# Value projections ahead of the first shift, first maxima in banks 5, 6 and 2, and value copies between the first exponentials

**Trace summary.** How to read it: one execution, slowest core, us unless ns; L and a number is a source line. 1 busy time by engine, 2 the same in 40 slices (tenths; PEclk the granted TensorE clock), 3 DMA queues, 4 the chain that set the end, 5 groups by cost and what they waited for, 6 DMA issues and landing times.

```text
span 104.0 us, 2599 instructions; the slowest of 8 cores (103.1 to 104.0 us)
## 1 busy us (share of the span) xinstructions
PE 90.5 (87%) x989; PEld 61.8 (59%) x991; DVE 69.9 (67%) x209; ACT 58.3 (56%) x140; POOL 13.5 (13%) x32
## 2 busy tenths in 40 slices
PE   5998989999999898862999798999869999899831
PEld 2667446997896575541455575666547667567620
DVE  1437984895579598680987989968799789204040
ACT  4225464630254583799635668556455777787510
POOL 7200000002900000028960000300000000000000
PEclk9999999999999999997559999999999999999997
DMA  2899952999300599894499950000000000000000
GB/s 66 152 282 284 288 198 28 270 197 261 96 23 9 180 252 222 215 208 109 120 210 237 214 115 0 0 6 0 6 0 0 0 6 0 17 0 3 6 0 11
DMA packets 4696, 11.16 MB, mean 107 GB/s; under 512 B 1065, under 2 KB 1321, under 8 KB 4684
## 3 DMA queue, kind: packets, MB, share of 16 engines
q1 hardware_dynamic: 4684, 10.99, 41.9%
HBM read 6.31 MB, written 0.07 MB: 61 GB/s over the span
## 4 chain that ended last, share of the span: by engine, by line
PE 64%; DVE 19%; ACT 9%; issue 5%; ACTq 0%; DVEq 0%
PE bank L616 11%; PE bank L670 10%; PE bank L648 7%; PE bank L398 6%; DVE mx L1131 5%; PE bank L441 3%; ACT vs L776 3%; PE bank L433 3%; PE bank L418 3%; PE bank L689 2%; DVE st L918 2%; PE bank L680 2%; PE bank L543 2%; DVE rsum L1149 2%; PE bank L478 2%
## 5 line engine op out<-in xcount | busy, mean ns | idle before, releaser
L1131 DVE TENSOR_REDUCE mx<-bank 112x1 f32<-112x500 f32 x48 | 30.1, 672 | 7.4 <-PE bank L616 7.4
L616 PE MATMUL bank<-kst,qblk 98*128 98x500 bf16 x48 | 18.1, 416 | 5.1 <-ACT vs L776 2.7
L648 PE MATMUL bank<-qblk,kst 98*128 98x112 bf16 x192 | 16.7, 213 | 0.4 <-ACT pf L871 0.2
L648 PEld LDWEIGHTS bank<-qblk,kst 98*128 98x128 bf16 x192 | 13.0, 99 | 6.0 <-ACT qblk L727 0.6
L871 ACT ACTIVATE pd<-bank 125x448 f32<-125x448 f32 x20 | 10.6, 544 | 7.4 <-PE bank L648 7.2
L616 PEld LDWEIGHTS bank<-kst,qblk 98*128 98x128 bf16 x48 | 4.7, 104 | 11.0 <-issue 6.7
L871 ACT ACTIVATE P0T<-bank 125x448 f32<-125x448 f32 x15 | 7.9, 546 | 3.2 <-PE bank L648 3.2
L398 PE MATMUL bank<-warm 128*128 128x512 bf16 x18 | 7.6, 537 | 1.4 <-DVE warm L946 1.2
L1149 DVE RECIPROCAL rsum<-bank 128x112 f32<-128x112 f32 x4 | 3.4, 853 | 7.9 <-PE bank L680 7.9
L776 ACT ACTIVATE vs<-bank,rstd 125x128 f32<-125x128 f32 x24 | 6.8, 370 | 3.3 <-PE bank L441 3.3
L670 PE MATMUL bank<-pd,vs 125*32 125x112 f32 x160 | 7.6, 265 | 0.0
(11 more groups left out here) (201 smaller groups left out, 158.8 us busy)
## 6 DMA issues: line engine op xcount, KB each, us to landing
kst<-kpc SPq DMA_DIRECT2D x24, 187.5 KB, 3.6
rB<-r_scr SPq DMA_DIRECT2D x2, 750.0 KB, 6.8
ctxn<-ctx SPq DMA_DIRECT2D x6, 224.0 KB
pd<-D SPq DMA_DIRECT2D x1, 513.5 KB, 5.0
pe<-E SPq DMA_DIRECT2D x1, 512.0 KB, 9.9
pd<-D SPq DMA_DIRECT2D x1, 449.5 KB, 6.6
pf<-F SPq DMA_DIRECT2D x1, 449.5 KB, 8.0
pc<-C SPq DMA_DIRECT2D x1, 448.0 KB, 7.4
```

The lines of the kernel that those rows point to most:

```text
L616: mm(bank[maxima_bank(n)][:, 0:CH], qblk[:, b, w, :], kst[b][:, w, c * CH:(c + 1) * CH], start=True, stop=True).then_inc(sem("a_full"), 1)
L648: last = mm(scB[n % 2][:, j * W2:(j + 1) * W2], kst[b][:, w, t * KP:t * KP + KW], qblk[:, b, w, 0:W2], start=True, stop=True)
L1131: v.tensor_reduce(mx[:, n // NC, n % NC:n % NC + 1], bank[maxima_bank(n)][0:W2, 0:CH], AX.X, ALU.max).then_inc(sem("a_free"), 1)
```

**Starting point.**

- time of the kernel before: 105.71 us, median of 3 (105.65 to 105.94)
- the profiled execution: 105.88 us
- its span, slowest core: 104.0 us (cores: 103.1 to 104.0)
- PE busy: 90.5 us, 87%
- PE weight load: 61.8 us, 59%
- DVE busy: 69.9 us, 67%
- ACT busy: 58.3 us, 56%
- POOL busy: 13.5 us, 13%
- chain that ended last: PE 64%, DVE 19%, ACT 9%, issue 5%

**Task.**

```python
def _L0_xcond_ref(x, anchor, ctx, ...):            # first layer
    nx = _layer_norm(x, ln_gamma, ln_beta)
    weights = softmax((nx @ Wq) @ (ctx @ Wk).T * H ** -0.5)
    combined = concatenate([nx, weights @ (ctx @ Wv), anchor])
    router_probs = softmax(combined @ router_W + router_b)
    h = silu(einsum('btc,ecr->bter', combined, e_w1) + e_b1)
    routed = sum((einsum('bter,erh->bteh', h, e_w2) + e_b2) * router_probs[..., None], axis=-2)
    g = sigmoid(silu(combined @ gate_w1 + gate_b1) @ gate_w2 + gate_b2)
    return x + g * (routed @ out_w + out_b)

def _L1_xcond_ref(x_q, ctx, t_vec, ...):           # second layer, x_q is the first one's output
    xq  = _ada_ln(x_q, t_vec, Wss_q, bss_q)        # (1 + scale) * normalised + shift
    xkv = _ada_ln(ctx, t_vec, Wss_kv, bss_kv)
    q = (xq @ Wq + bq)                             # 16 heads of 8
    k, v = split(xkv @ Wkv + bkv)
    attn = softmax(q @ k.T / sqrt(8))              # per head, over 1500 context rows
    return x_q + (attn @ v) @ Wp + bp
```

**Modification.** Four things change together.

- Value projections: batch 0's third one comes before the queries are spread over the slots, and batch 1's three come before the first maximum, after the second one, and after the seventh; before, one stood there and two in the loop. ScalarE copies the second and third out after the exponentials of units 1 and 4.
- Banks: the first 18 maxima use banks 5, 6 and 2 in turn (before: the first 12 used 2, 3, 5 and 6), and the third projection of batch 1 has bank 3.
- Filler products: `idle(1)`, a product of zeros into bank 7, before each of the maxima 3 to 6; one instead of two before the first shift and before the second layer norm.
- Order of smaller steps: the Newton steps and the transposition of batch 1's deviations earlier, the parts of batch 0's keys on ScalarE and VectorE in another order, GpSimd's last two key parts of batch 1 behind the first shift, and the copies of batch 1's keys in another order.

```diff
--- before.py
+++ after.py
@@ -62,9 +62,10 @@
 FIRST = 2 * NC + 2
 LEAD = 2
 SECOND = (14, 18)
-MAXIMA_5 = HW * NC
-MAXIMA_6 = 2 * MAXIMA_5
+MAXIMA_5 = 3 * HW * NC // 2
+MAXIMA_6 = 2 * HW * NC
 COPY_AT = 2
+VALUES_AT = {1: 1, 4: 2}
 TAIL = 12
 HV = NF * H + E
 
@@ -91,16 +92,16 @@
 R_AT, R_W = columns(("blocks", NF * Q // 2), ("one", Q), ("router_b", E), ("expert_b2", H))
 
 
-BESIDE = sorted([(2 * c, 0, "v1_", c) for c in range(1, NC)] + [(7, 1, "yc", 0)]
+BESIDE = sorted([(7, 1, "yc", 0)]
                 + [(SETS[k][3] - LEAD, 4, "m", k) for k in range(1, len(SETS))]
                 + [(KT * g + KT + after, stage, name, g) for g in range(GROUPS)
                    for after, stage, name in ((5, 2, "sum"), (9, 5, "y"))])
 
 
 TURNS = (["Wqk", "bT"] + [f"cT{b}_{c}" for c in range(NC) for b in range(B)] + ["rT0", "ss", "kvc", "wc0"]
-         + ["k0_0", "k0_1", "rT1", "k0_2", "wc1", "k1_0", "k1_1", "v1_0", "m0"]
+         + ["k0_0", "rT1", "k0_1", "k0_2", "wc1", "k1_0", "k1_1", "v1_0", "v1_1", "m0"]
          + ["yc" if name == "yc" else f"{name}{k}" for _, _, name, k in BESIDE])
-APART = {"k1_2": 2, "v0_0": 5, "v0_1": 6, "v0_2": 3}
+APART = {"k1_2": 2, "v0_0": 5, "v0_1": 6, "v0_2": 3, "v1_2": 3}
 
 
 def beside(n):
@@ -115,7 +116,9 @@
 
 def maxima_bank(n):
 
-    ring = (2, 3, 5, 6) if n < MAXIMA_5 else (2, 3, 6) if n < MAXIMA_6 else (2, 3)
+    if n < MAXIMA_5:
+        return (5, 6, 2)[n % 3]
+    ring = (3, 6, 2) if n < MAXIMA_6 else (3, 2)
     return ring[n % len(ring)]
 
 
@@ -303,10 +306,14 @@
                     sp.dma_start(kst[b][slot:SLOTS:len(K_PART), lo:hi, 0:S],
                                  kpc[b][16 * lo:16 * hi, part, :]).then_inc(sem(f"k_copied{b}_{half}"), 16)
 
-            for b in range(B):
-                for half in range(2):
-                    for part in range(3):
-                        copy_keys(b, half, part)
+            for half in range(2):
+                for part in range(3):
+                    copy_keys(0, half, part)
+            for half in range(2):
+                for part in range(2):
+                    copy_keys(1, half, part)
+            for half in range(2):
+                copy_keys(1, half, 2)
             for b in range(B):
                 sp.wait_ge(*been_read(f"y{2 * b + 1}"))
                 sp.dma_start(out[:, b * T:b * T + T], yT[:, b * T:b * T + T]).then_inc(sem("stored"), 16)
@@ -346,15 +353,17 @@
                 at = slice(c * CH, (c + 1) * CH)
                 pool.wait_ge(sem(f"k{b}_whole"), c + 1)
                 pool.wait_ge(sem(f"kpart{b}_0"), c + 1)
-                g.tensor_tensor(kr[b][:, at], kr[b][:, at], kpc[b][:, 0, at], ALU.subtract).then_inc(sem(f"k{b}_rest"), 1)
-
-            for c in range(NC):
-                rest(1, c)
-                if c:
-                    third_part(1, c - 1)
-            third_part(1, NC - 1)
+                g.tensor_tensor(kr[b][:, at], kr[b][:, at], kpc[b][:, 0, at], ALU.subtract).then_inc(rest_of(b, c)[0], 1)
+
             pool.wait_ge(sem("loaded_G"), 16)
             g.tensor_copy(selS[:, :].rearrange("k (w x) -> k w x", x=VW), pg[:, G_AT["sums"]].unsqueeze(2).broadcast_to((128, HW, VW))).then_inc(sem("selS_ready"), 1)
+            rest(1, 0)
+            rest(1, 1)
+            third_part(1, 0)
+            rest(1, 2)
+            pool.wait_ge(sem("nm_ready"), 1)
+            third_part(1, 1)
+            third_part(1, 2)
             pool.wait_ge(sem("x1_ready"), 1)
             pool.wait_ge(*been_read("yc"))
             for b in range(B):
@@ -375,8 +384,8 @@
 
             def layer_norm_var(n):
 
+                mm(bank[3][0:Q, 0:1], small["eps"].broadcast_to((128, Q)), small["mean"], start=True, stop=False)
                 pe.wait_ge(sem("sq_ready"), n + 1)
-                mm(bank[3][0:Q, 0:1], small["eps"].broadcast_to((128, Q)), small["mean"], start=True, stop=False)
                 mm(bank[3][0:Q, 0:1], sq[n][:, :], small["mean"], start=False, stop=True).then_inc(sem("var_ready"), 1)
 
             def layer_norm_spread(n):
@@ -535,6 +544,7 @@
             pe.wait_ge(sem("eT_ready"), 1)
             pe.wait_ge(sem("loaded_D1"), 16)
             mm(evt, pd[:, D_AT["Wv"]], eT[:, :], start=True, stop=True).then_inc(sem("evt_full"), 1)
+            deviations(1)
             anchors(3)
             keys(0, 1)
             pe.wait_ge(sem("evt_ready"), 1)
@@ -549,7 +559,6 @@
                 last = mm(bank[2][:, e * Q:(e + 1) * Q], lw[:, e:e + 1].broadcast_to((Q, 128)), ident[0:Q, 0:Q], start=True, stop=True)
             last.then_inc(sem("lwB_ready"), 1)
             tr(lwt, lw[:, :], ident[0:Q, 0:Q]).then_inc(sem("lwt_full"), 1)
-            deviations(1)
             pe.wait_ge(sem("loaded_E"), 16)
             pe.wait_ge(sem("hs_ready"), 1)
             mm(bank[4][:, 0:Q], gw2, hs[:, NF - 1, :], start=True, stop=True).then_inc(sem("gate_ready"), 1)
@@ -569,15 +578,15 @@
 
             pe.wait_ge(sem("x1_ready"), 1)
             mm(bank[2][:, 0:Q], center, x1T[:, :], start=True, stop=True).then_inc(sem("xc_ready"), 1)
-            idle(2)
+            idle(1)
             layer_norm_var(1)
             pe.wait_ge(sem("xs_ready"), B)
             mm(bank[7][:, 0:Q], Wq1, xs[:, :], start=True, stop=True).then_inc(sem("qraw_full"), 1)
             value_projection(0, 0)
+            value_projection(0, 1)
+            layer_norm_spread(1)
             keys(1, 0)
-            layer_norm_spread(1)
-            value_projection(0, 1)
-            keys(1, 1)
+            value_projection(0, 2)
 
             for c in range(2):
                 pe.wait_ge(*been_read(f"v0_{c}"))
@@ -589,8 +598,9 @@
                               start=(part == 0), stop=(part == 2))
                 if w % 2:
                     last.then_inc(sem("qs_ready"), 1)
+            keys(1, 1)
             keys(1, 2)
-            value_projection(0, 2)
+            value_projection(1, 0)
 
 
             def maxima(n):
@@ -606,10 +616,12 @@
                 if maxima_bank(n) == 6:
                     pe.wait_ge(sem("qblk_ready1"), 1)
                 if n == 0:
-                    pe.wait_ge(*been_read("k1_2"))
-                    pe.wait_ge(*been_read("v0_2"))
                     pe.wait_ge(sem("ones_loaded"), 16 * B)
                     pe.wait_ge(sem("kst_padded"), B)
+                if n == 2:
+                    pe.wait_ge(*been_read("k1_2"))
+                if n == MAXIMA_5:
+                    pe.wait_ge(*been_read("v1_2"))
                 before = [k for k in range(n) if maxima_bank(k) == maxima_bank(n)]
                 if before:
                     pe.wait_ge(sem("a_free"), before[-1] + 1)
@@ -662,7 +674,7 @@
                     if g >= 2:
                         pe.wait_ge(sem("acc_copied"), g - 1)
                     else:
-                        pe.wait_ge(sem("a_free"), (MAXIMA_5, MAXIMA_6)[g])
+                        pe.wait_ge(sem("a_free"), 1 + max(n for n in range(MAXIMA) if maxima_bank(n) == 5 + g))
                 pe.wait_ge(sem("exp_done"), units[-1] + 1)
                 products = sorted((t, w, j, n) for n in units for t, w, j in in_unit(n)[2])
                 for t, w, j, n in products:
@@ -698,12 +710,17 @@
 
             for k in range(FIRST):
                 if k == FIRST - 1:
-                    value_projection(1, 0)
-                    pe.wait_ge(sem("qblk_ready3"), 1)
-                    idle(2)
+                    pe.wait_ge(*been_read("v0_2"))
+                    value_projection(1, 2)
+                    idle(1)
                     spread_maxima(0)
                 maxima(k)
-            stages = {"v1_": lambda c: value_projection(1, c), "yc": lambda _: shift_projection(),
+                if k == 1:
+                    value_projection(1, 1)
+                    pe.wait_ge(sem("qblk_ready3"), 1)
+                if 2 < k < FIRST - 1:
+                    idle(1)
+            stages = {"yc": lambda _: shift_projection(),
                       "m": spread_maxima, "sum": sums, "y": project}
             for n in range(UNITS + TAIL):
                 for k in maxima_at(n):
@@ -794,6 +811,7 @@
             run(P0T[:, TPC * c:TPC * c + TPC, :].rearrange("p t q -> p (t q)"), s0[c][0:KP, 0:TPC * 128], ACT.Copy).then_inc(sem(f"p0T_ready{c}"), 1)
             act.wait_ge(sem("evt_full"), 1)
             run(evT[:, :], evt, ACT.Copy).then_inc(sem("evt_ready"), 1)
+            copy_deviations(1)
             first_part(0, 0)
 
             act.wait_ge(sem("lmx_ready"), 1)
@@ -806,28 +824,28 @@
 
             act.wait_ge(sem("lwt_full"), 1)
             run(lwT[:, :], lwt, ACT.Copy, scale=2.0).then_inc(sem("lwT_ready"), 1)
-            copy_deviations(1)
             first_part(0, 1)
-            second_part(0, 0)
             act.wait_ge(sem("gate_ready"), 1)
             act.wait_ge(sem("hgb_ready"), 1)
             run(gth[:, :], bank[4][:, 0:Q], ACT.Tanh, scale=0.25, bias=hgb[:, 0:1]).then_inc(sem("gth_ready"), 1)
+            first_part(0, 2)
```

(25 more changed lines are left out.)

**Outcome.** Change in run time: -0.76%.

The changed kernel takes 105.07 us (median of 18 runs), the kernel before 106.09 us beside it; the ratio is 0.9924 with a 95% interval of 0.9894 to 0.9953. It is faster by 0.8 us (0.0076 of 106.09 us; the two medians lie 1.02 us apart), a small difference but clear of the noise, where 2.4 us were forecast, and lies above the range of 102.1 to 104.9 us. The profiled execution took 104.76 us, with a span of 102.9 us on its slowest core, core 2.

The account below looks back on a forecast made before the run. Bounds: TensorE's 2.67 us wait for bank 3, then VectorE's maxima, then a full TensorE. Gains of 1.6, 0.7 and 0.4 us made 2.7 us, less 0.3 us left 2.4 us: 103.3 us forecast, range 102.1 to 104.9.

Parts of the forecast that it names:

- The wait ahead of the first maximum goes, net 1.6 us: Before the first maximum: the 2.67 us wait for bank 3 goes, one projection of 1.10 us comes instead, net 1.6 us.
- 0.7 us between the first maxima and the first shift: First maxima to first shift: about 0.7 us back from a 1.91 us projection at slower clock and 0.97 us VectorE idle.
- 0.4 us in the loop, less 0.3 us for three banks and the value copies: Loop: two 1.10 us projections leave TensorE, 0.4 us won under VectorE's limit; 0.3 us off for three banks and value copies.
- The clock should stay near full, as no long idle is left: First maxima: TensorE's clock, 0.52 from 48.6 to 55.2 us before, stays near full, helping the 0.7 us gain.
- The rival: Clock falls again, later, where TensorE is full, while bank 3 or a late value copy stalls the loop: 106.4 us; slower 0.06.
- The old fall of the clock was worth something in the sum: Clock of 0.52 from 48.6 to 55.2 us: avoiding it was to help the 0.7 us before the shift come true.

**Why the prediction was wrong.**

The main cause of the measured outcome: the change brought the whole loop forward by about 4 us, and gave about 3 us of it back, because TensorE's granted clock now fell from 1.00 to 0.50 (2.4 to 1.2 GHz) from about 57 to 64 us on most cores, a stretch in which TensorE is nearly full even at the full clock (busy 6.25 to 6.34 of 7 us). With twelve products of zeros added to the first units of the loop the clock stayed at 1.00 there and the changed kernel took 102.68 us (ratio 0.9646 to the kernel before, against 0.9924 without them). With two of the three value projections of batch 1 simply left in the loop, and the rest of the change kept, it took 102.75 us (0.9632). Point by point (a *maximum* is the product from which VectorE takes the maxima of the scores, the *shift* the product that spreads them into the queries' rows, behind which the loop starts):

- *The wait ahead of the first maximum goes, net 1.6 us.* Right in mechanism, too small. From the queries' products (TensorE's 24 products of 128 x 112) to the first maximum every core took 3.8 us instead of 5.8, 2.0 us less. A further 1.2 us came from ahead of them, for which the sum had no term: they started at 41.7 us in the median of the cores instead of 42.9. Which of the reordered steps did that was not tried apart.
- *0.7 us between the first maxima and the first shift.* It was 0.6 us in the median of the cores (4.8 us instead of 5.4), and 0.9 us on core 4, where the old fall of the clock came earliest. Projections there took 1.04 us at full clock instead of 1.91 us. With that the shift came 3.8 us earlier, where 2.3 us had been counted.
- *0.4 us in the loop, less 0.3 us for three banks and the value copies.* From the first shift to the end the cores with the full clock took 49.0 us against 49.4 to 49.9 before, 0.4 us or more won and not 0.1. TensorE did wait 0.59 us there for the value copy that frees bank 3, but VectorE had maxima to reduce meanwhile, on core 3 ten of them without a gap from 54.43 us. Three banks and the copies between exponentials are therefore not where the gain went.
- *The clock should stay near full, as no long idle is left.* This is the step that failed. It was read off one place only, the old fall at 48.6 to 55.2 us, and there it came true: the granted clock was 1.00 up to 54 us. But the two projections that were moved forward had been TensorE's work in the loop's first units, where VectorE's reductions set the pace. Without them TensorE was busy 1.67 to 2.21 of 3 us from 54 to 57 us, while VectorE was busy 2.90 to 3.00 of 3 us. Then, on five of the eight cores, the clock fell, and it stayed at 0.50 for about 7 us, past the end of that stretch and into the one where TensorE is nearly full. These cores took 51.9 to 52.6 us from the first shift to the end, 2.9 to 3.6 us more than the three others. The Trainium skill, "TensorE: Matmul & The Clock Gate", Part 1, describes a clock gate set by how busy TensorE has been recently, whose two usual states are a half and a full rate. The trace agrees on the two rates: stretches lie at 0.50 or 1.00, those between are ones that hold a change of level.
- *The rival named this very fall.* It was a clock that falls later, into the stretch where TensorE is full, with a stall at bank 3 or at a late value copy beside it; it was priced at 106.4 us, and a slower kernel was given 0.06. The fall came at about the loss that this supposes, 3 us, and the stall cost nothing that shows. The time was 105.07 us and not 106.4 because the gain beneath was about 4 us and not 2.4. So the right direction of the forecast, faster, was luck: its own gain of 2.4 us less the 3 us of the fall would have made the kernel slower.
- *The old fall of the clock was worth something in the sum.* It was worth little. With ten fillers in the kernel before, in its wait of 2.67 us, the clock was 1.00 where it had been 0.52 and the kernel took 105.83 us, 0.5% less (0.9948). A clock of 0.50 cost little where VectorE set the pace, and about 3 us where TensorE is nearly full: core 2 and core 3 of the same execution ended at 102.9 and 99.3 us.

The same program falls on some cores and not on others. Over 18 executions, 38 of 144 cores kept a mean clock of 0.989 or more and ended at 98.6 to 99.8 us, the other 106 had 0.965 or less, and no execution had more than four of the first kind; so the slowest core, which is the time, had always fallen. Core 2, which fell, and core 3, which did not, ran the same products within 0.1 us of each other up to 55.8 us, and TensorE was busy 2.03 to 2.12 of 3 us from 54 to 57 us on the three cores that kept the clock, which lies among the 1.67 to 2.21 us of the five that fell. What decides between them stays open.

The two remedies also show that early projections are not bad in themselves. With the projections left in the loop the cores took 49.5 to 50.1 us from the first shift to the end, the full-clock cores of the changed kernel 49.0 us, 0.5 to 1.1 us less. The eight cores together still lost by it, as most of them fell.

The value copies were tested apart, but not cleanly: dealt out one by one or two by two behind six exponentials, the kernel took 106.16 us (0.9956). TensorE was busy 2.20 of 3 us from 54 to 57 us, as in the changed kernel, its pause of 0.80 us for VectorE's maxima stayed, and the later last copies made it wait 1.24 to 1.52 us at bank 3, where it had waited at most 0.59 us. The four fillers between the first maxima, left out, changed nothing (105.38 us, 0.9918).

**What to carry to other kernels.**

Work moved out of a stretch thins that stretch: when TensorE's work is pulled forward into idle time, look at how busy TensorE is where the work came from, and ask which stretch follows, since a lowered clock can last into it (about 7 us here). A clock that fell under another engine's pace was nearly free here (0.55 us); the fall a few microseconds later, where TensorE is nearly full, cost about 3 us. So read the granted clock stretch by stretch beside what sets the pace there. And compare the cores of one execution: three that end 3 us before the other five show a gain that the time of the slowest hides.

**What the runs showed of the hardware.**

- The fall needed no long standstill. On core 2 TensorE's longest idle time between 54 and 57 us was 0.80 us, and it was busy 2.21 of 3 us there; a pause of 2.67 us stood ahead of the old fall. The same pause of 0.80 us stood on the cores that kept the clock. The same Trainium skill page, in "A second HAM failure mode: psum-queue depth-cycling", tells of a kernel whose clock swings because TensorE idles briefly and often between groups of products. The trace agrees in that the pauses are short, the longest 0.80 us; the clock fell here once and did not swing.
- Products of zeros count as activity: 12 of them, each pair 0.60 us long, held the clock at 1.00 from 54 to 72 us on all eight cores of the profile, and in all four executions no core had a mean clock under 0.981.
- VectorE's small cast of the maxima (L1140 before, L1156 after) took 0.32 us on core 4 and 0.53 us on core 3 of the kernel before, while GpSimd was busy on key parts, and 0.17 us in the changed kernel, where GpSimd's part ends at that point (core 2: 49.97 us, the cast starts at 49.93 us). The two go together in these traces; it was not tried apart.
